# Binary pre-activation convolution block: who makes the last images' additions, and in which order their residuals are laid out

## The chip, the cores and the metric

The kernel runs on one core of one Trainium2 chip. The metric is device time in microseconds (us) of one execution; "the span" is the part of it that the profiler's instructions cover. Engines: TensorE (PE; its weight loads are PEld), VectorE (DVE), ScalarE (ACT), GpSimd (POOL) and SyncE (SP), which here only issues loads and stores; 16 DMA engines move the data.

## What is computed

The input x has 32 images of 128 channels and 32 x 32 pixels, float32. The reference, cut to what matters:

```python
g = group_norm(x, groups=32, eps=1e-5)            # no weights
a = bn(conv(sign(pad(g)), sign(w1)), ...1)        # 2 x 3 taps, padded below and at both sides
y = bn(conv(sign(pad(relu(a))), sign(w2)), ...2)
out = x + relu(y + g)
```

Both batch norms use given means and variances, so each is a scale and a shift per channel. With `rstd` and the mean of the group norm, `g = (x - mean) * rstd`, and the second batch norm's shift and `-mean * rstd` together make `z_bias`; the convolutions are of +1 and -1 (the kernel counts in halves, hence `half_scale`).

## The kernel before

**Layout.** Channels lie on the 128 partitions; an image is a row of 1024 float32 (4 KB) in `xs`, 512 KB in all. All 32 images stay in SBUF: the output is added into `xs` in place and stored from there. Even and odd image rows are handled apart ("parity", `by_parity`): the sums of a convolution lie in PSUM (`acc`) as 512 even and 512 odd columns.

**Stages of image i.** Moments (VectorE, L355) and scalars (GpSimd, L617 to L644) give mean, `rstd`, `y_scale` and `z_bias`. ScalarE writes signs into `planes` (L281), VectorE takes differences of rows (L400), TensorE convolves (L741 for the part that both parities share, L759 for each one's own), ScalarE's threshold (L296) gives the second convolution's signs, and the same again. Then the part that the change touches:

- `residual` (VectorE, L422 to L426): u = sums * y_scale + x, one instruction for each parity, from parity order in PSUM to image order in `u`, a ring of 6 slots (`RING`, slot i mod 6). For image 31 (L411 to L421) it goes by two halves, two instructions each, with the last half of image 30's addition between them.
- `relu` (ScalarE, L323): u = relu(u * rstd + z_bias) in place; image 31 by halves (L319).
- The addition x += u. Odd images up to 25 by an adding DMA from GpSimd's queue (`add_by_dma`, L650). Even images up to 26 by GpSimd in quarters of 256 columns (`add_input`, L664), two at step t = i + 5 and two at t = i + 6, each pair behind a wait for `diffs_ready[1]`, VectorE's differences of an image that is under way in that step. The last `TAIL` = 5 images (27 to 31) are shared: GpSimd takes the first half of images 27 to 30 in two quarters, VectorE the second half (`finish`, L446) and all of image 31.
- The store, from SyncE's queue, in order: whole images 0 to 26 (L236), then halves (L244), each behind a wait for its addition: 27, 28, 29 first half and second half, 30 second and first, 31 first and second.

**Order.** Every engine runs a loop over steps t, written out by hand, and its instructions in that order; waits on semaphores connect the engines, and an instruction that waits holds up all that is queued behind it on its engine. At step t TensorE makes the first convolution of image t and the second of image t - 3, VectorE the residual of image t - 3, ScalarE the relu of t - 4, GpSimd the additions of t - 5 and t - 6. GpSimd's step (L673 to L691) is, in order: `add_by_dma(t - 5)`, the second half of `add_input(t - 6)` at even t, the first half of `add_input(t - 5)`, then scalars. `wait_added(eng, i)` waits until image i's addition is done, as the ring slot may be written again only then.

Of the kernel before, what the change touches and what calls it, by code (L numbers as in the profile page):

```python
# [21 lines left out]
def bass_preact_binary_conv(nc, x, w, prm, out):  # L22
# [28 lines left out]
    TAIL = 5  # L51
# [3 lines left out]
    RING = 6  # L55
    Y_MAX = float(TAPS * C)
# [5 lines left out]
    with ExitStack() as ctx:  # L62
# [74 lines left out]
        conv_done = [sem(f"conv_done{l}") for l in range(L)]  # L137
        u_ready = sem("u_ready")
# [40 lines left out]
        def by_dma(i):  # L179

            return i % 2 == 1 and i < B - TAIL

        def added(i):

            return sum(0 if by_dma(n) else ADDS // HALVES if n >= B - TAIL else ADDS for n in range(i + 1))

        def wait_added(eng, i):

            if by_dma(i):
                eng.wait_ge(x_added[i % RING], 16 * (i // RING + 1))  # L190
            else:
                eng.wait_ge(out_ready, added(i))
# [5 lines left out]
        def even_odd(tile):  # L198

            full = tile.rearrange("p r c -> p (r c)")  # L200
            return bass.AP(full.tensor, full.offset + 1,
                           [list(full.ap[0]), [EROWS * WP, 2], [WP, HR], [1, W]])

# [15 lines left out]
        def _(sp):  # L219
# [14 lines left out]
            for i in range(B - TAIL):  # L234
                wait_added(sp, i)
                sp.dma_start(out_dram[i], xs[:, i, :]).then_inc(stored, 16)  # L236

            def store_half(i, h):
                n = i - (B - TAIL)
                if h == 0 and i < B - 1:  # L240
                    sp.wait_ge(out_ready, added(i))
                else:
                    sp.wait_ge(tail_out, n + (h if i == B - 1 else 0) + 1)
                sp.dma_start(out_dram[i][:, half(h)], xs[:, i, half(h)]).then_inc(stored, 16)  # L244

            for i in range(B - TAIL, B):
                for h in (1, 0) if i == B - 2 else (0, 1):
                    store_half(i, h)
# [3 lines left out]
        def _(act):  # L252
# [58 lines left out]
            def relu(i):  # L311

                if not has(i):
                    return
                act.wait_ge(bias_ready, i // BATCH + 1)
                if i == B - 1:
                    for h in range(HALVES):
                        act.wait_ge(tail_u, h + 1)
                        nc.scalar.activation(u[:, i % RING, half(h)], u[:, i % RING, half(h)], ACT.Relu, bias=z_bias[:, i:i + 1],  # L319
                                             scale=rstd[:, i:i + 1]).then_inc(tail_v, 1)  # L320
                    return
                act.wait_ge(u_ready, i + 1)
                nc.scalar.activation(u[:, i % RING, :], u[:, i % RING, :], ACT.Relu, bias=z_bias[:, i:i + 1],  # L323
                                     scale=rstd[:, i:i + 1]).then_inc(v_ready, 1)
# [13 lines left out]
        def _(dve):  # L338
# [63 lines left out]
            def residual(i):  # L402
# [5 lines left out]
                dve.wait_ge(scal_step, scals(i // BATCH) + SCAL)  # L408
                if i >= RING:
                    wait_added(dve, i - RING)  # L410
                if i == B - 1:  # L411
                    for h in range(HALVES):
                        rows = slice(h * (HR // HALVES), (h + 1) * (HR // HALVES))
                        for e in range(2):
                            ins = nc.vector.scalar_tensor_tensor(
                                out=by_parity(u[:, i % RING, :])[:, e, rows], in0=sums[:, e, :].rearrange("p (r c) -> p r c", c=W)[:, rows],
                                scalar=y_scale[:, i:i + 1], in1=by_parity(image(i))[:, e, rows], op0=ALU.mult, op1=ALU.add)
                        ins.then_inc(tail_u, 1)
                        if h == 0:
                            finish(i - 1)  # L420
                    return  # L421
# [17 lines left out]
            def finish(i):  # L439

                for h in range(0 if i == B - 1 else 1, HALVES):
                    if i == B - 1:
                        dve.wait_ge(tail_v, h + 1)
                    else:
                        dve.wait_ge(v_ready, i + 1)
                    nc.vector.tensor_tensor(xs[:, i, half(h)], xs[:, i, half(h)], u[:, i % RING, half(h)], ALU.add).then_inc(tail_out, 1)  # L446
# [63 lines left out]
            def step(t):  # L510
# [17 lines left out]
                if t == B + 2:  # L528
                    finish(B - 3)
# [12 lines left out]
                if B - TAIL <= t - 4 < B - 3:  # L542
                    finish(t - 4)
                if t == B + 3:
                    finish(B - 1)
# [5 lines left out]
        def _(pool):  # L551
# [93 lines left out]

            def add_by_dma(i):
# [5 lines left out]
            def add_input(i, h0, h1, diffs_done):  # L652

                if not 0 <= i < B - 1 or by_dma(i):
                    return
                if i >= B - TAIL:
                    h1 = min(h1, ADDS // HALVES)
                else:
                    pool.wait_ge(diffs_ready[1], diffs_done)
# [13 lines left out]
            for t in range(END + 1):  # L673
# [8 lines left out]
                if t % 2 == 0:  # L682
                    add_input(t - 6, 2, ADDS, min(t, B))
                add_input(t - 5, 0, 2, min(t, B))
# [114 lines left out]
```

## Time and profile before

| what | value |
|---|---|
| median of 3 runs | 156.11 us (155.77 to 157.27) |
| the profiled execution's own time | 155.71 us |
| its span | 153.9 us |
| mean granted TensorE clock in it | 0.983 |
| busy: PE, DVE, ACT, POOL | 140.5, 137.5, 133.2, 96.8 us |
| DMA | 41.31 MB, mean 268 GB/s |

The profile is one execution. "Busy" is the time in which an engine has an instruction under way. A chain is followed back from the last instruction to what released it at each step. In the rows, L664 is line 664 of the kernel, `out<-in` names the tiles, `x10` counts merged instructions (a merged row's length is from the first's start to the last's end), and the DMA share is the mean busy share of the 16 DMA engines (short stretches can read a little over 1).

### The profile page before, as it was taken

The numbers are of one execution on the slowest core, as the hardware profiler recorded it, in microseconds if no ns is written. First come the engines' busy times: TensorE is split into PE (matmuls) and PEld (weight loads), VectorE is DVE, ScalarE is ACT, GpSimd is POOL, SyncE is SP. The second block draws the span as 40 slices with busy tenths as digits, with TensorE's granted clock in tenths as the row PEclk, the third lists the DMA queues.
The fourth block names the chain that finished last, engine by engine and source line by source line (L and its number), as shares of the span: only waits on it lengthen the run. The fifth ranks groups of instructions, "written<-read, shape, count | busy, mean of one in ns | idle before, by whom it ended". The sixth has DMA issues, their size and how long they took to land.

```text
span 153.9 us, 2336 instructions
## 1 busy us (share of the span) xinstructions
PE 140.5 (91%) x625; PEld 60.4 (39%) x625; DVE 137.5 (89%) x288; ACT 133.2 (87%) x152; POOL 96.8 (63%) x193
## 2 busy tenths in 40 slices
PE   6779999999999999999999999999999999999300
PEld 2224444344444444444444444444444344444100
DVE  2999899999999999999899989999998788877980
ACT  3259757999999999999999999999999999979720
POOL 1776424264598658764778277945876488833990
PEclk9999999999999999999999999999999999999985
DMA  5999999999999999998393919394657729563677
GB/s 160 363 413 416 410 411 407 374 343 333 330 370 294 416 317 348 312 302 303 72 317 77 291 69 268 141 219 192 134 229 171 290 53 300 143 192 136 259 284 275
DMA packets 12396, 41.31 MB, mean 268 GB/s; under 512 B 1504, under 2 KB 1504, under 8 KB 12384
## 3 DMA queue, kind: packets, MB, share of 16 engines
q1 hardware_dynamic: 10368, 34.35, 57.2%
q0 software_dynamic: 1872, 6.82, 23.1%
q8 instruction: 5, 0.08, 0.2%
q14 instruction: 7, 0.06, 0.1%
q10 hardware_dynamic: 144, 0.00, 0.1%
HBM read 17.57 MB, written 16.78 MB: 223 GB/s over the span
## 4 chain that ended last, share of the span: by engine, by line
PE 72%; POOL 8%; DVE 8%; ACT 4%; issue 2%; DMA 2%; POOLq 1%; ACTq 0%; DVEq 0%
PE acc L759 41%; PE acc L741 21%; PE acc L720 10%; POOL xs L664 5%; DVE bn L355 4%; ACT planes L296 2%; DMA xs<-x 2%; DVE u L423 2%; DVE diffs L400 1%; ACT u L323 1%; POOLq L62 1%; ACT planes L281 1%; POOL th L598 0%; DVE stat L364 0%; POOL planes L589 0%
## 5 line engine op out<-in xcount | busy, mean ns | idle before, releaser
L759 PE MATMUL acc<-diffs,w_sign 128*128 128x512 bf16 x324 | 80.0, 383 | 0.1
L664 POOL TENSOR_TENSOR xs<-xs,u 128x256 f32<-128x256 f32 x64 | 48.0, 783 | 26.9 <-DVE diffs L400 15.7
L759 PEld LDWEIGHTS acc<-diffs,w_sign 128*128 128x128 bf16 x324 | 31.0, 97 | 41.4 <-issue 3.9
L400 DVE TENSOR_TENSOR diffs<-planes 128x1088 bf16<-128x1088 bf16 x54 | 38.9, 720 | 6.4 <-ACT planes L296 6.4
L741 PE MATMUL acc<-planes,w_sum 128*128 128x512 bf16 x162 | 44.5, 384 | 0.0
L423 DVE SCALAR_TENSOR_TENSOR u<-acc,y_scale,xs 128x512 f32<-128x512 f32 x62 | 43.4, 742 | 0.3
L355 DVE BATCH_NORM_STATS2 bn<-xs 128x6 f32<-128x512 f32 x64 | 41.8, 664 | 1.5 <-DMA xs<-x 1.5
L281 ACT ACTIVATE planes<-xs,neg_mean 128x1024 bf16<-128x1024 f32 x32 | 36.9, 1152 | 6.1 <-POOL neg_mean L585 5.8
L323 ACT ACTIVATE u<-u,z_bias,rstd 128x1024 f32<-128x1024 f32 x31 | 38.4, 1240 | 0.8 <-DVE u L423 0.8
L296 ACT ACTIVATE planes<-acc,th_bias 128x1024 bf16<-128x1024 f32 x32 | 35.5, 1109 | 1.8 <-PE acc L720 1.5
L309 ACT COPY acc<-acc 128x512 f32<-128x512 f32 x50 | 29.4, 589 | 4.0 <-PE acc L741 3.9
L720 PE MATMUL acc<-planes,w_sign 128*128 128x512 bf16 x120 | 29.1, 383 | 2.0 <-ACT w_sign L263 1.4
L741 PEld LDWEIGHTS acc<-planes,w_sum 128*128 128x128 bf16 x162 | 15.8, 98 | 19.9
L720 PEld LDWEIGHTS acc<-planes,w_sign 128*128 128x128 bf16 x120 | 11.4, 97 | 17.2 <-ACT w_sign L263 1.9
L650 POOL DMA_DIRECT2D xs<-u x13 | 12.1, 934 | 2.5 <-POOL gtmp L623 2.3
L627 POOL TENSOR_TENSOR rstd<-gtmp,neg_half 128x4 f32<-128x4 f32 x8 | 10.3, 1283 | 0.7
L617 POOL TENSOR_TENSOR neg_mean<-gstat,neg_share 128x4 f32<-128x4 f32 (+1 forms) x8 | 1.6, 198 | 11.4 <-DVE gstat L384 11.4
L364 DVE BATCH_NORM_AGGREGATE stat<-bn 128x2 f32<-128x12 f32 x32 | 6.6, 206 | 0.5
L701 PE MATMUL acc<-warm 128*128 128x512 bf16 x16 | 5.6, 529 | 1.2 <-DVE warm L339 1.2
L446 DVE TENSOR_TENSOR xs<-xs,u 128x512 f32<-128x512 f32 x6 | 5.4, 921 | 1.0 <-ACT u L323 1.0
L633 POOL TENSOR_TENSOR mean_shift<-neg_mean,rstd 128x4 f32<-128x4 f32 x8 | 3.4, 428 | 0.6
L701 PEld LDWEIGHTS acc<-warm 128*128 128x128 bf16 x16 | 2.0, 129 | 4.3 <-issue 2.7
(61 smaller groups left out, 44.6 us busy)
## 6 DMA issues: line engine op xcount, KB each, us to landing
xs<-x SPq DMA_DIRECT2D x31, 512.0 KB, 6.1
out<-xs SPq DMA_DIRECT2D x27, 512.0 KB, 3.1
xs<-u POOLq DMA_DIRECT2D x13, 512.0 KB, 5.3
out<-xs SPq DMA_DIRECT2D x10, 256.0 KB, 2.3
w_raw<-w SPq DMA_DIRECT2D x2, 384.0 KB, 6.1
xs<-x SPq DMA_DIRECT2D x2, 256.0 KB, 2.8
prm_sb<-prm ACTq DMA_DIRECT2D x1, 4.0 KB, 2.9
```

The costliest lines, as they stand in the source:

```text
L281: nc.scalar.activation(even_odd(planes[0][:, i % BATCH]), by_parity(image(i)), ACT.Sign, bias=neg_mean[:, i:i + 1]).then_inc(planes_ready[ ...
L296: nc.scalar.activation(even_odd(planes[1][:, q]), acc[0][:, q].rearrange("p e (r c) -> p e r c", c=W), ACT.Sign, bias=th_bias[:]).then_inc ...
L309: nc.scalar.copy(sums[:, 1, :], sums[:, 0, :]).then_inc(seeded[l], 1)
L323: nc.scalar.activation(u[:, i % RING, :], u[:, i % RING, :], ACT.Relu, bias=z_bias[:, i:i + 1], scale=rstd[:, i:i + 1]).then_inc(v_ready, 1)
L355: ins = nc.vector.bn_stats(bn6[:, i % BATCH, h, :], image(i)[:, half(h)])
L400: nc.vector.tensor_tensor(diffs[l][:, q].rearrange("p e r c -> p e (r c)"), even, odd, ALU.subtract).then_inc(diffs_ready[l], 1)
L423: ins = nc.vector.scalar_tensor_tensor(out=by_parity(u[:, i % RING, :])[:, e], in0=sums[:, e, :].rearrange("p (r c) -> p r c", c=W), scala ...
L650: pool.dma_start(image(i), u[:, i % RING, :], accum_op=ALU.add).then_inc(x_added[i % RING], 16)
L664: nc.gpsimd.tensor_tensor(xi, xi, u[:, i % RING, half(h, ADDS)], ALU.add).then_inc(out_ready, 1)
L720: ins = nc.tensor.matmul(acc[0][:, i % 2, e, :], w_sign[:, 0, g * KW + k, :], row[:, :, k:k + W], start=(g + k == 0), stop=(g == 1 and k = ...
L741: ins = nc.tensor.matmul(sums[:, 0, :], w_sum[:, l, k, :], planes[l][:, i % SLOTS[l], EROWS:EROWS + HR, k:k + W], start=(k == 0), stop=(k ...
L759: ins = nc.tensor.matmul(sums[:, e, :], w_sign[:, l, e * KW + k, :], diffs[l][:, q, e, :, k:k + W], start=False, stop=(k == KW - 1), skip_ ...
```

## The change

- The DMA-added images become the odd ones up to 27, and 28. GpSimd adds all four quarters of 29 in one go, and the quarters of image 26's second half no longer wait for VectorE's differences. Image 27, 28 and 30 are no longer halved between GpSimd and VectorE; VectorE adds both halves of 30 and of 31, after image 31's residual.
- For images 30 and 31 (`BASED`) GpSimd computes a base, x * rstd + z_bias, at the end of its steps 30 and 31, in parity order into the image's ring slot. VectorE's residual is then sums * half_scale + base, in parity order in place: one instruction for image 30, one for each half of 31. ScalarE's relu takes no scale or bias there and writes image order into another ring slot (`BRANCH_SLOT`: image 26's for 30, image 30's for 31), for which it waits until image 26 is added.
- The base waits for `z_bias` and for the addition of image i - 6 (24 by GpSimd, 25 by DMA).
- Stores: whole images 0 to 27, halves of 29, first half of 30, whole 28, second half of 30, halves of 31.

```diff
@@ -48,11 +48,13 @@
     PLAIN = 0
     SEEDS = (B - 7, B - 3)
     WARM = 4
-    TAIL = 5
+    TAIL = 3
     LATE = B - 2
     SLOTS = (BATCH, 2)
     DIFFS = (2, BATCH)
     RING = 6
+    BASED = (B - 2, B - 1)
+    BRANCH_SLOT = {B - 2: (B - 6) % RING, B - 1: (B - 2) % RING}
     Y_MAX = float(TAPS * C)
     assert C == P and HALF == 512 and B % BATCH == 0
 
@@ -135,6 +137,7 @@
         shared_done = [sem(f"shared_done{l}") for l in range(L)]
         seeded = [sem(f"seeded{l}") for l in range(L)]
         conv_done = [sem(f"conv_done{l}") for l in range(L)]
+        base_ready = sem("base_ready")
         u_ready = sem("u_ready")
         v_ready = sem("v_ready")
         out_ready = sem("out_ready")
@@ -178,16 +181,20 @@
 
         def by_dma(i):
 
-            return i % 2 == 1 and i < B - TAIL
-
-        def added(i):
-
-            return sum(0 if by_dma(n) else ADDS // HALVES if n >= B - TAIL else ADDS for n in range(i + 1))
+            return i < B - TAIL and (i % 2 == 1 or i == B - 4)
+
+        def on_vector(i):
+
+            return i >= B - 2
+
+        def added(i, h=HALVES - 1):
+
+            return ADDS * sum(not by_dma(n) for n in range(i)) + (h + 1) * ADDS // HALVES
 
         def wait_added(eng, i):
 
             if by_dma(i):
-                eng.wait_ge(x_added[i % RING], 16 * (i // RING + 1))
+                eng.wait_ge(x_added[i % RING], 16 * sum(by_dma(n) for n in range(i % RING, i + 1, RING)))
             else:
                 eng.wait_ge(out_ready, added(i))
 
@@ -200,6 +207,14 @@
             full = tile.rearrange("p r c -> p (r c)")
             return bass.AP(full.tensor, full.offset + 1,
                            [list(full.ap[0]), [EROWS * WP, 2], [WP, HR], [1, W]])
+
+        def sorted_rows(i):
+
+            return u[:, i % RING, :].rearrange("p (e s) -> p e s", e=2)
+
+        def branch(i):
+
+            return u[:, BRANCH_SLOT.get(i, i % RING), :]
 
         def half(h, n=HALVES):
             return slice(h * (PIX // n), (h + 1) * (PIX // n))
@@ -231,21 +246,26 @@
             for i in range(BATCH, B):
                 sp.wait_ge(x_loaded[i % BATCH], 16 * (i // BATCH))
                 sp.dma_start(xs[:, i, :], x_dram[i]).then_inc(x_loaded[i % BATCH], 16)
-            for i in range(B - TAIL):
+            def store(i):
                 wait_added(sp, i)
                 sp.dma_start(out_dram[i], xs[:, i, :]).then_inc(stored, 16)
 
             def store_half(i, h):
-                n = i - (B - TAIL)
-                if h == 0 and i < B - 1:
-                    sp.wait_ge(out_ready, added(i))
+                if on_vector(i):
+                    sp.wait_ge(tail_out, HALVES * (i - (B - 2)) + h + 1)
                 else:
-                    sp.wait_ge(tail_out, n + (h if i == B - 1 else 0) + 1)
+                    sp.wait_ge(out_ready, added(i, h))
                 sp.dma_start(out_dram[i][:, half(h)], xs[:, i, half(h)]).then_inc(stored, 16)
 
-            for i in range(B - TAIL, B):
-                for h in (1, 0) if i == B - 2 else (0, 1):
-                    store_half(i, h)
+            for i in range(B - 4):
+                store(i)
+            store_half(B - 3, 0)
+            store_half(B - 3, 1)
+            store_half(B - 2, 0)
+            store(B - 4)
+            store_half(B - 2, 1)
+            store_half(B - 1, 0)
+            store_half(B - 1, 1)
             sp.wait_ge(stored, 16 * (B - TAIL + TAIL * HALVES))
 
         @block.scalar
@@ -312,13 +332,20 @@
 
                 if not has(i):
                     return
+                if i in BASED:
+                    z = sorted_rows(i).rearrange("p e (r c) -> p e r c", c=W)
+                    if i == B - 1:
+                        act.wait_ge(v_ready, B - 1)
+                        for h in range(HALVES):
+                            rows = slice(h * HR // HALVES, (h + 1) * HR // HALVES)
+                            act.wait_ge(tail_u, h + 2)
+                            nc.scalar.activation(by_parity(branch(i))[:, :, rows], z[:, :, rows], ACT.Relu).then_inc(tail_v, 1)
+                    else:
+                        act.wait_ge(tail_u, 1)
+                        act.wait_ge(out_ready, added(B - 6))
+                        nc.scalar.activation(by_parity(branch(i)), z, ACT.Relu).then_inc(v_ready, 1)
+                    return
                 act.wait_ge(bias_ready, i // BATCH + 1)
-                if i == B - 1:
-                    for h in range(HALVES):
-                        act.wait_ge(tail_u, h + 1)
-                        nc.scalar.activation(u[:, i % RING, half(h)], u[:, i % RING, half(h)], ACT.Relu, bias=z_bias[:, i:i + 1],
-                                             scale=rstd[:, i:i + 1]).then_inc(tail_v, 1)
-                    return
                 act.wait_ge(u_ready, i + 1)
                 nc.scalar.activation(u[:, i % RING, :], u[:, i % RING, :], ACT.Relu, bias=z_bias[:, i:i + 1],
                                      scale=rstd[:, i:i + 1]).then_inc(v_ready, 1)
@@ -406,19 +433,17 @@
                 sums = bank(1, i)
                 dve.wait_ge(conv_done[1], i + 1)
                 dve.wait_ge(scal_step, scals(i // BATCH) + SCAL)
+                if i in BASED:
+                    dve.wait_ge(base_ready, i - BASED[0] + 1)
+                    z = sorted_rows(i)
+                    parts = HALVES if i == B - 1 else 1
+                    for h in range(parts):
+                        cols = slice(h * HALF // parts, (h + 1) * HALF // parts)
+                        nc.vector.scalar_tensor_tensor(out=z[:, :, cols], in0=sums[:, :, cols], scalar=half_scale[:], in1=z[:, :, cols],
+                                                       op0=ALU.mult, op1=ALU.add).then_inc(tail_u, 1)
+                    return
                 if i >= RING:
                     wait_added(dve, i - RING)
-                if i == B - 1:
-                    for h in range(HALVES):
-                        rows = slice(h * (HR // HALVES), (h + 1) * (HR // HALVES))
-                        for e in range(2):
-                            ins = nc.vector.scalar_tensor_tensor(
-                                out=by_parity(u[:, i % RING, :])[:, e, rows], in0=sums[:, e, :].rearrange("p (r c) -> p r c", c=W)[:, rows],
-                                scalar=y_scale[:, i:i + 1], in1=by_parity(image(i))[:, e, rows], op0=ALU.mult, op1=ALU.add)
-                        ins.then_inc(tail_u, 1)
-                        if h == 0:
-                            finish(i - 1)
-                    return
                 for e in range(2):
                     ins = nc.vector.scalar_tensor_tensor(
                         out=by_parity(u[:, i % RING, :])[:, e], in0=sums[:, e, :].rearrange("p (r c) -> p r c", c=W),
@@ -438,12 +463,12 @@
 
             def finish(i):
 
-                for h in range(0 if i == B - 1 else 1, HALVES):
+                for h in range(HALVES):
                     if i == B - 1:
                         dve.wait_ge(tail_v, h + 1)
                     else:
                         dve.wait_ge(v_ready, i + 1)
-                    nc.vector.tensor_tensor(xs[:, i, half(h)], xs[:, i, half(h)], u[:, i % RING, half(h)], ALU.add).then_inc(tail_out, 1)
+                    nc.vector.tensor_tensor(xs[:, i, half(h)], xs[:, i, half(h)], branch(i)[:, half(h)], ALU.add).then_inc(tail_out, 1)
 
             def early_moments(i, h=None):
                 for n in range(2) if h is None else (h,):
@@ -525,8 +550,6 @@
                 if folding:
                     fold(1, *chain)
                     fold(2, *chain)
-                if t == B + 2:
-                    finish(B - 3)
                 residual(t - 3)
                 if t - 2 in range(*SEEDS):
                     late_seed(t - 2)
@@ -539,9 +562,8 @@
                     fold(4, *chain)
                     moments(1, t + AHEAD)
                 aggregate(t + AHEAD)
-                if B - TAIL <= t - 4 < B - 3:
-                    finish(t - 4)
-                if t == B + 3:
+                if t == END - 1:
+                    finish(B - 2)
                     finish(B - 1)
 
             for t in range(END):
@@ -643,6 +665,13 @@
 
                 nc.gpsimd.tensor_tensor(z_bias[:, b * BATCH:(b + 1) * BATCH], mean_shift[:], z_shift[:].to_broadcast([P, BATCH]), ALU.add).then_inc(bias_ready, 1)
 
+            def base(i):
+
+                pool.wait_ge(bias_ready, i // BATCH + 1)
+                wait_added(pool, i - RING)
+                nc.gpsimd.tensor_scalar(sorted_rows(i).rearrange("p e (r c) -> p e r c", c=W), by_parity(image(i)),
+                                        rstd[:, i:i + 1], z_bias[:, i:i + 1], ALU.mult, ALU.add).then_inc(base_ready, 1)
+
             def add_by_dma(i):
 
                 if has(i) and by_dma(i):
@@ -651,11 +680,9 @@
 
             def add_input(i, h0, h1, diffs_done):
 
-                if not 0 <= i < B - 1 or by_dma(i):
-                    return
-                if i >= B - TAIL:
-                    h1 = min(h1, ADDS // HALVES)
-                else:
+                if not has(i) or by_dma(i) or on_vector(i):
+                    return
+                if diffs_done < B:
                     pool.wait_ge(diffs_ready[1], diffs_done)
                 if h0 == 0:
                     pool.wait_ge(v_ready, i + 1)
@@ -679,9 +706,15 @@
                 if spread and t % BATCH == 3:
                     scalars(b, 0, 1)
                 add_by_dma(t - 5)
-                if t % 2 == 0:
-                    add_input(t - 6, 2, ADDS, min(t, B))
-                add_input(t - 5, 0, 2, min(t, B))
+                if t - 5 == B - 3:
+                    add_input(B - 3, 0, ADDS, B)
+                else:
+                    if t % 2 == 0:
+                        add_input(t - 6, 2, ADDS, min(t, B))
+                    if t % 2 == 1:
+                        add_input(t - 5, 0, 2, min(t, B))
+                if t in BASED:
+                    base(t)
                 if spread and t % BATCH == 3:
                     scalars(b, 1, 4)
                 elif spread and t % BATCH == 0:
```

## Rows read from the trace of the kernel before

**Rows 1.** Chain that ended last, by engine; one piece (start, us, what).

```profile
PE 72%; POOL 8%; DVE 8%; ACT 4%; issue 2%; DMA 2%; POOLq 1%; ACTq 0%; DVEq 0%
...
140.88 5.14 POOL xs L664 x6
```

**Rows 2.** Timeline of TensorE, near its end (start, us, engine line operation).

```profile
137.11 1.48 PE L759 MATMUL acc<-diffs,w_sign 128*128 128x512 bf16 x6
...
143.06 0.82 PE L759 MATMUL acc<-diffs,w_sign 128*128 128x512 bf16 x3
```

**Rows 3.** Timeline of GpSimd from 120 us (brackets: idle before, releaser).

```profile
124.64 0.89 POOL L650 DMA_DIRECT2D xs<-u  x1 [0.59 <-POOL gtmp L623]
...
131.72 0.94 POOL L650 DMA_DIRECT2D xs<-u  x1
132.67 1.45 POOL L664 TENSOR_TENSOR xs<-xs,u 128x256 f32<-128x256 f32 x2
136.62 1.41 POOL L664 TENSOR_TENSOR xs<-xs,u 128x256 f32<-128x256 f32 x2 [2.50 <-DVE diffs L400]
140.88 9.22 POOL L664 TENSOR_TENSOR xs<-xs,u 128x256 f32<-128x256 f32 x10 [2.85 <-DVE diffs L400]
```

**Rows 4.** Timeline of VectorE from 131 us.

```profile
134.61 0.72 DVE L400 TENSOR_TENSOR diffs<-planes 128x1088 bf16<-128x1088 bf16 x1
...
144.09 0.68 DVE L446 TENSOR_TENSOR xs<-xs,u 128x512 f32<-128x512 f32 x1
144.68 0.86 DVE L415 SCALAR_TENSOR_TENSOR u<-acc,y_scale,xs 128x256 f32<-128x256 f32 x2
...
147.29 2.23 DVE L446 TENSOR_TENSOR xs<-xs,u 128x512 f32<-128x512 f32 x2
```

**Rows 5.** Busy time by stretch (last two columns: DMA share, GB/s).

```profile
126.00:128.60 2.60, 2.60 (x14) 1.15 (x12) 2.29 (x4) 2.60 (x4) 2.43 (x4) 1.00 1.05 202
...
137.20:138.40 1.20, 1.20 (x7) 0.50 (x6) 0.86 (x2) 1.09 (x2) 0.83 (x2) 1.00 0.06 24
138.40:139.80 1.40, 1.40 (x8) 0.63 (x7) 0.69 (x1) 1.40 (x2) 0.00 (x0) 1.00 0.90 369
139.80:143.00 3.20, 3.20 (x16) 1.41 (x15) 2.92 (x5) 3.16 (x5) 2.12 (x3) 1.00 0.01 4
...
144.40:148.60 4.20, 0.00 (x0) 0.00 (x0) 4.20 (x8) 2.73 (x3) 4.20 (x5) 1.00 0.67 251
148.60:153.00 4.40, 0.00 (x0) 0.00 (x0) 0.92 (x1) 0.00 (x0) 1.50 (x2) 0.50 0.95 355
```

**Rows 6.** DMA queues: packets, MB, share of 16 engines' span.

```profile
q1 hardware_dynamic: 10368, 34.35, 57.2%
q0 software_dynamic: 1872, 6.82, 23.1%
```

**Rows 7.** SyncE's stores, and landing of the eight adding DMAs from 70 us.

```profile
127.01 0.33 SPq L236 DMA_DIRECT2D out<-xs  x1
...
137.73 0.33 SPq L236 DMA_DIRECT2D out<-xs  x1
...
DMA to landing us min/median/max: 4.5/4.6/6.3
```

**Rows 8.** Timeline of ScalarE from 134 us: the relus of images 27 and 28.

```profile
137.79 1.24 ACT L323 ACTIVATE u<-u,z_bias,rstd 128x1024 f32<-128x1024 f32 x1
...
140.45 1.24 ACT L323 ACTIVATE u<-u,z_bias,rstd 128x1024 f32<-128x1024 f32 x1
```

**Rows 9.** Groups by line: shapes, count | busy us, mean ns | idle before.

```profile
L619 POOL TENSOR_SCALAR gtmp<-gstat 128x4 f32<-128x4 f32 x8 | 1.5, 193 | 0.7
...
L591 POOL CAST planes<-neg_sign 128x64 bf16<-128x64 f32 x1 | 0.3, 297 | 0.0
...
L423 DVE SCALAR_TENSOR_TENSOR u<-acc,y_scale,xs 128x512 f32<-128x512 f32 x14 | 9.8, 744 | 0.3
...
L415 DVE SCALAR_TENSOR_TENSOR u<-acc,y_scale,xs 128x256 f32<-128x256 f32 x4 | 1.7, 471 | 0.0
```

## The prediction

> **What bounds the kernel now.** I read the chain that ended last first [rows 1]. TensorE carries 72% of it, and its last matmuls end at 143.06 + 0.82 = 143.88 us [rows 2]. From 140.88 us on the chain is GpSimd's quarter additions. So the time is made by two parts: a TensorE part up to 143.9 us, and a tail of 10 us in which outputs are finished and stored. The diff touches only the tail, so the question is what ends last there.
>
> In GpSimd's timeline [rows 3] the reader is to see one block of ten quarter additions from 140.88 to 150.10, because image 26's second half waits for the differences of image 31 (2.85 us idle) and images 27 to 30 queue behind it. A quarter takes 0.71 us where two stand alone (1.41), 0.92 on average in the block (9.22), beside VectorE's own additions, which stretch too, from 0.68 to 1.1 [rows 3, 4]. The last two stores (image 31) have their data at 149.5 [rows 4], but stand in SyncE's queue behind image 30's first half, which waits for GpSimd.
>
> Then the DMA engines, by stretches [rows 5]. They are nearly idle from 139.8 to 143.0 (share 0.01), two thirds busy from 144.4 to 148.6 and full from 148.6 to 153.0 (0.95); that is the end of the last store, 0.9 us ahead of the span's end. The page's queues price a transfer: 57.2% of 153.9 us for 34.35 MB is 2.56 us a MB, 1.34 us for a plain 512 KB store; 23.1% for 6.82 MB is 5.21 us a MB, 2.73 us for an adding DMA of 512 KB [rows 6]. The stretches agree: an add alone holds the engines (share 1.05) at 202 GB/s for 2.6 us, a store alone moves at about 370 [rows 5]. A store issued at 127.01, in the middle of an add, does not raise the rate before 128.6 [rows 5, 7]: add and store share the same time, they don't overlap. Check on the tail: six images (26 to 31) from 143.0 need 6 x 1.34 = 8.0 us, ending at 151.1; they end at 153.0, so only 1.9 us of DMA time stand free there, beside the 3.2 us before.
>
> **The change part by part.** *GpSimd* loses six quarters (images 27, 28, 30) and gains two (29): ten become six, and image 26's second half no longer waits for the differences. It gains two 1024-element bases and two DMA issues of 0.94 us [rows 3]. In order of its queue: image 24's additions end at 134.12; base of 30; image 26's first half, still behind the differences of image 30, 136.62 to 138.03; base of 31, which also waits for image 25's DMA (its store leaves at 137.73, so it has landed [rows 7]; a landing after 138.05 would hold all that is queued behind); the add of 27; 26's second half; the add of 28; four quarters of 29.
>
> What a base costs no row shows. Upper end: it is as slow as four two-operand quarters, 4 x 0.71 = 2.84 us. Lower end: it costs nothing, since the DMA behind it must wait for image 27's relu anyway, which ends at 137.79 + 1.24 = 139.03 [rows 8], and 138.05 + 1.0 is still hidden. Between them: a cast of 64 elements takes 0.30 us and an operation on 4 elements 0.19 [rows 9], which is 1.7 ns an element and would make 1.9 us. A base reads one tensor in place of two, so I take half of the four quarters, 1.42 us. The Trainium skill (GPSIMD Engine Reference, section "Performance versus the Vector engine", 3.1) lays the two-operand rate on two reads that share one port, and gives 1.03 cycles at 1.2 GHz for a light one-operand body. An estimate from it is 0.88 + 0.19 = 1.07 us, by which the sum below would be 0.4 us lower; the two-operand part fits the trace, 0.19 us and 2.1 ns an element [rows 9]; the one-operand rate no row here shows.
>
> So the base of 30 runs from 134.12 to 135.55, in the idle time before 136.62: free. It may stretch VectorE's differences (134.61 to 135.33) by the 0.5 us that additions show when they meet [rows 3, 4]; TensorE wants those only at 137.11 [rows 2], so that is hidden. The base of 31 runs from 138.05 to 139.47, and the add of 27 is issued at 139.5, 0.45 us after the 139.05 that the relu of 27 alone would allow. An issue comes to transfers 1.4 us later (124.64 to 126.0 [rows 3, 5]). The first add's bytes move from 140.9. Image 26 is finished at 140.45 + 1.42 = 141.9 (142.3 before), the add of 28 is issued at once (relu of 28 ends at 141.69 [rows 8]), and image 29 is done by 143.5 + 4 x 0.72 = 146.4, or 147 where VectorE's additions run beside it.
>
> *VectorE* loses three halves (27, 28, 29) and gains one (30). Its residual of 30 becomes one instruction: from 256 to 512 elements costs 0.744 - 0.471 = 0.273 us [rows 9], so 1024 cost 0.744 + 0.546 = 1.29 us; each half of image 31 becomes one instruction of 0.74 in place of two (0.86 [rows 4]). It starts them when TensorE is done: 30 at about 142.6, 31 at 143.95 in place of 144.68, ending at 145.4. Both bases are long ready, so that wait costs nothing. *ScalarE's* relu of 30 follows at 143.95 to 145.2, and its new wait for image 26's additions (141.9) is over, so nothing behind it (the relu of 31) waits longer; that it now writes rows of alternating parity I cost at nothing, as the DMA backlog below covers it. Then four halves on VectorE: two beside GpSimd at 1.05 to 1.1, two free at 0.68: 145.4 + 2.15 + 1.4 = 148.9. The engines' last addition comes at 148.9 in place of 150.1, 1.2 us earlier.
>
> *DMA* pays for it. Two adds of 2.73 us join six images of 1.34: 5.46 + 8.04 = 13.5 us, all of it from 140.9 on (image 25's store is through at 139.8 [rows 5]). Is there a gap in it? The add of 27 moves to 143.6 and has landed at about 144.2; image 26's store and the add of 28 then run to 147.7; by that time the stores of 27, both halves of 29 and the first half of 30 are issued (SyncE waits for 27's landing, then for GpSimd and VectorE: 144.2 to 147.4), 3.4 us more, up to 151.1. The store of 28 needs its add landed (148.3) and 0.7 us of lead (137.73 to 138.4 [rows 5, 7]): 149.0, well before 151.1. The last three halves follow it in SyncE's queue, and their data stand ready from 148.9 at the latest. No gap, so the transfers end at 140.9 + 13.5 = 154.4, and 0.9 us later the span: 155.3 us, 1.4 above 153.9.
>
> The profiled execution took 155.71 us, 1.81 around its span, so this is 157.1; the median of the three runs is 0.4 above that execution, which gives **157.5 us** against 156.11, 0.9% slower. About 1% (1.56 us) is what a measurement of this kernel can tell from no change. Ends: with the base hidden, 0.45 less, 157.0. With the base at 2.84, the base of 30 ends at 136.96 and moves the additions of 26 by 0.4, the base of 31 ends at 141.3, the add starts 1.8 later: 159.3.
>
> **The rivals.**
> *Faster: the adds hide beside the stores* and the end is VectorE's 148.9. A store issued at 137.73 was through at 139.8, 2.1 us later [rows 5, 7]; issued at 149.0 the last would be through at 151.1, span 152.0, **154.2 us** (-1.2%). For it: the engines do finish earlier, and the DMA engines had 5 us free. Against it: share 1.05 in an add alone, and a store behind it that did not move.
> *Slower: one DMA engine falls behind in an add.* The add issued at 131.72 let its store go only at 137.73, 6.0 us later, and another took 6.3; the other six in the quiet stretch took 4.5 to 4.6 (extremes and median in [rows 7]; the issue in [rows 3]). From 137.2 to 138.4 the share was 0.06, one engine of sixteen still moving 1.2 us after the others [rows 5]. In the tail before there is no add, and with gaps a late engine catches up; after, there are two adds and no gap, so all later stores on that engine are 1.25 us late: **158.7 us** (+1.7%). Two of eight adds, with two adds: 2/8 to nearly 4/9. It decides as soon as the store queue has no free time left. The Trainium skill (DMA: Bandwidth & Descriptors, section "Latency and other measured facts") says that two of the engines are usually slower, and guesses that GpSimd's descriptor rings cause it. By that rule every add would pay, here 1.25 us; the trace shows it in two of eight.
> *Slower: the base is as slow as two-operand additions*, **159.3 us** (+2.0%). For it: the cast, with one operand, is already at 1.7 of the additions' 2.1 ns an element [rows 9]; against it: one operand fewer.
> That the change doesn't do what it says would show as GpSimd still last; its queue above ends at 147, so I give it nothing.
>
> **How the numbers follow.** Forecast 0.52, of which 0.11 is more than 1% slower (a base over about 1.65 us); late engine 0.28 (0.26 slower); slow base 0.08, all slower; faster rival 0.12 (0.10 faster, the rest within 1%). Faster 0.10; slower 0.11 + 0.26 + 0.08 = 0.45; the rest 0.45. The range reaches up to the slow base, 159.3, and down to 155.3, between forecast and faster rival; outside it are most of the faster case and the late engine together with a slow base, under 0.2. The likeliest case alone spans 157.0 to 158.2.
>
> **What would show it.** Right: DMA share near 1 without a gap from about 141 us to the last store; two adds issued at about 139.5 and 141.9; VectorE's last addition near 149 and GpSimd's near 147; TensorE's end unchanged at 143.9; the span ending over 6 us behind the last addition, not 3.8 as before. Wrong: a share below 0.8 after 144, or an end within 4 us of VectorE's last addition (faster rival); a base of over 2 us, or an add issued after 140.5 (slow base); one engine's share, 0.06, alone at the end (late engine).

## The result, and the profile after

The changed kernel takes 158.62 us (median of 20 runs, 157.25 to 159.14) against 157.13 for the kernel before in 20 runs: ratio **1.0087**, 95% interval 1.0067 to 1.0107. The forecast was 157.5 over 156.11, 1.0089. The change makes the kernel slower, clear of noise, by a little under 1%. Two of the first three runs of the kernel before, from which the forecast took its 156.11, lay lower than most of its 20, so the ratio is the number to compare, not the time.

The profiled execution took 157.77 us with a span of 155.7, 1.8 above the one before. Not all of that is the change's: 0.58 us are there when the tail begins. TensorE's last matmuls (its timeline after; start, us, operation) end at 141.65 + 2.81 = 144.46 against 143.88 [rows 2], since those of image 0 had started at 8.77 in place of 8.17; over the profiles here this end lies anywhere from 143.8 to 145.6, in no order of the kernels. So I measure each profile's **tail**, from the end of TensorE's last matmul to the end of the span: 10.02 us before, 11.24 after, 1.22 more.

```profile
141.65 2.81 PE L792 MATMUL acc<-diffs,w_sign 128*128 128x512 bf16 x12
```

GpSimd's timeline, which answers to [rows 3] (L672 is a base, L679 an adding DMA, L691 quarters):

```profile
134.87 1.20 POOL L672 TENSOR_SCALAR u<-xs,rstd,z_bias 128x1024 f32<-128x1024 f32 x1 [0.18 <-POOL xs L691]
137.36 1.41 POOL L691 TENSOR_TENSOR xs<-xs,u 128x256 f32<-128x256 f32 x2 [1.29 <-DVE diffs L427]
138.76 1.20 POOL L672 TENSOR_SCALAR u<-xs,rstd,z_bias 128x1024 f32<-128x1024 f32 x1
139.91 0.90 POOL L679 DMA_DIRECT2D xs<-u  x1
140.54 1.72 POOL L691 TENSOR_TENSOR xs<-xs,u 128x256 f32<-128x256 f32 x2
142.56 0.87 POOL L679 DMA_DIRECT2D xs<-u  x1 [0.31 <-ACT u L350]
145.59 3.67 POOL L691 TENSOR_TENSOR xs<-xs,u 128x256 f32<-128x256 f32 x4 [2.16 <-ACT u L350]
```

The block of ten quarters is gone, and a base takes 1.20 us. But image 29's four quarters wait 2.16 us for ScalarE's relu and end at 149.26. VectorE's timeline shows why (L427 differences, L442 the residuals with base, L471 its additions; compare [rows 4]):

```profile
140.65 2.20 DVE L427 TENSOR_TENSOR diffs<-planes 128x1088 bf16<-128x1088 bf16 x1 [2.01 <-ACT planes L316]
142.78 1.39 DVE L448 SCALAR_TENSOR_TENSOR u<-acc,y_scale,xs 128x512 f32<-128x512 f32 x2
144.09 2.58 DVE L442 SCALAR_TENSOR_TENSOR u<-acc,half_scale,u 128x1024 f32<-128x1024 f32 x3
146.60 3.81 DVE L471 TENSOR_TENSOR xs<-xs,u 128x512 f32<-128x512 f32 x4
```

The differences of image 31 take 2.20 us where others take 0.72: they begin while GpSimd makes the two quarters of image 26 (140.54 to 142.26), which no longer wait for them, and end 0.6 us after these. The residuals behind them are late too; e1 below shows by how much.

The DMA engines, by stretches (last two columns: share and GB/s; compare [rows 5]), and the queues ([rows 6]):

```profile
139.20:141.20 2.00, 2.00 (x10) 0.87 (x9) 0.55 (x1) 2.00 (x4) 2.00 (x3) 1.00 0.00 0
141.20:143.80 2.60, 2.60 (x13) 1.14 (x12) 2.60 (x3) 1.55 (x2) 1.93 (x3) 1.00 1.05 200
143.80:149.80 6.00, 0.66 (x3) 0.10 (x1) 6.00 (x8) 3.34 (x4) 3.67 (x4) 0.78 1.01 301
149.80:150.20 0.40, 0.00 (x0) 0.00 (x0) 0.40 (x2) 0.00 (x0) 0.00 (x0) 0.50 0.38 133
150.20:154.90 4.70, 0.00 (x0) 0.00 (x0) 0.21 (x1) 0.00 (x0) 0.00 (x0) 0.50 1.00 386
```
```profile
q1 hardware_dynamic: 10080, 34.35, 56.5%
q0 software_dynamic: 2160, 7.87, 26.3%
```

From the first late add's bytes at 141.2 the engines are full to the end, but for 0.4 us: 13.7 us for work priced at 13.5 (the queues give the same prices: 26.3% of 155.7 us for 15 adds is 2.73 us each). The gap at 149.8 is small, but it says something: the queue had run dry, so in this execution what followed it waited for an engine, not for DMA time.

### The profile page after: what moved, and what is told of

The parts are those of the page before. It is cut to its first block, busy times and chain, and to the rows that moved or that the text cites. A ratio compares the mean times of both kernels' runs of the same rounds, so it can differ in the third digit from the quotient of the medians.

```text
span 155.7 us, 2331 instructions
## 1 busy us (share of the span) xinstructions
PE 141.5 (91%) x625; PEld 60.6 (39%) x625; DVE 137.8 (88%) x283; ACT 132.4 (85%) x152; POOL 96.7 (62%) x193
## 3 DMA queue, kind: packets, MB, share of 16 engines
q0 software_dynamic: 2160, 7.87, 26.3%
## 4 chain that ended last, share of the span: by engine, by line
PE 73%; DVE 11%; issue 4%; ACT 3%; DMA 2%; POOL 2%; DVEq 1%; SPq 0%; ACTq 0%; POOLq 0%
PE acc L792 40%; PE acc L774 20%; PE acc L753 12%; DVE bn L382 3%; DVE u L448 2%; DMA xs<-x 2%; DVE xs L471 2%; DVE u L442 2%; ACT planes L316 1%; DVE diffs L427 1%; ACT u L350 1%; ACT planes L301 1%; DVEq L64 1%; POOL th L620 0%; DVE stat L391 0%
## 5 line engine op out<-in xcount | busy, mean ns | idle before, releaser
L691 POOL TENSOR_TENSOR xs<-xs,u 128x256 f32<-128x256 f32 x60 | 44.2, 771 | 25.0 <-DVE diffs L427 11.6
L427 DVE TENSOR_TENSOR diffs<-planes 128x1088 bf16<-128x1088 bf16 x54 | 40.9, 759 | 7.7 <-ACT planes L316 7.6
L448 DVE SCALAR_TENSOR_TENSOR u<-acc,y_scale,xs 128x512 f32<-128x512 f32 x60 | 41.9, 740 | 0.2
L350 ACT ACTIVATE u<-u,z_bias,rstd 128x1024 f32<-128x1024 f32 x30 | 37.2, 1239 | 1.5 <-DVE u L448 1.5
L679 POOL DMA_DIRECT2D xs<-u x15 | 13.8, 923 | 2.8 <-POOL gtmp L645 2.3
L734 PE MATMUL acc<-warm 128*128 128x512 bf16 x16 | 6.6, 602 | 1.2 <-DVE warm L366 1.2
L471 DVE TENSOR_TENSOR xs<-xs,u 128x512 f32<-128x512 f32 x4 | 3.8, 1010 | 0.0
```

The source lines that it names most:

```text
L427: nc.vector.tensor_tensor(diffs[l][:, q].rearrange("p e r c -> p e (r c)"), even, odd, ALU.subtract).then_inc(diffs_ready[l], 1)
L448: ins = nc.vector.scalar_tensor_tensor(out=by_parity(u[:, i % RING, :])[:, e], in0=sums[:, e, :].rearrange("p (r c) -> p r c", c=W), scala ...
L679: pool.dma_start(image(i), u[:, i % RING, :], accum_op=ALU.add).then_inc(x_added[i % RING], 16)
L691: nc.gpsimd.tensor_tensor(xi, xi, u[:, i % RING, half(h, ADDS)], ALU.add).then_inc(out_ready, 1)
```

## The experiments

Theory A: the DMA time of the two added transfers sets the end. Rival B: the held-up differences do, by way of the last additions. Then the parts of the change one by one, and a version that follows from the answers. Ratios are to the kernel before in runs on the same chip: e1, e2, e2b and e5 on one, e3, e4, e6 and e7 on a second, e8 and e9 on a third. Tails are from one profile each, to about 0.1 us; they leave out where TensorE's part ended.

| kernel | ratio (95% interval) | tail, us |
|---|---|---|
| before | 1 | 10.02 |
| changed | 1.0087 (1.0067 to 1.0107) | 11.24 |
| e1 wait for the differences put back | 1.0117 (1.0081 to 1.0154) | 11.10 |
| e2 without the adds of 27 and 28 | 1.0047 (1.0019 to 1.0075) | 10.39 |
| e2b without the add of 28 | 1.0077 (1.0044 to 1.0110) | 11.27 |
| e5 a third adding DMA | 1.0257 (1.0225 to 1.0289) | 13.70 |
| e3 bases alone | 0.9983 (0.9959 to 1.0007) | 9.92 |
| e4 dealing alone | 1.0191 (1.0157 to 1.0225) | 12.69 |
| e6 wait back and no add of 28 | 0.9969 (0.9942 to 0.9995) | 9.33 |
| e7 one add, halves as before | 0.9903 (0.9867 to 0.9938) | 8.58 |
| e8 as e7, without bases | 0.9919 (0.9891 to 0.9948) | 8.54 |
| e9 as e7, without the wait | 0.9951 (0.9919 to 0.9982) | 9.14 |

**e1: the wait put back.**

```diff
-                if diffs_done < B:
+                if h1 - h0 < ADDS:
                     pool.wait_ge(diffs_ready[1], diffs_done)
```

> The changed kernel with one wait put back: GpSimd's additions of image 26's second half wait for VectorE's differences of image 31 again. Both theories: those differences fall from 2.20 us to about 0.73, and VectorE's residuals of 29 to 31 start about 1.4 us earlier. Theory A (DMA time sets the end): the ratio to the kernel before stays at that of the changed kernel, 1.0087, or falls by the short gap in the DMA share at 149.8 to 150.2 us, so 1.005 to 1.010. Rival B (the held-up differences set the end, by way of the last additions at 150.4 us): the end falls by the same 1.2 to 1.4 us, ratio 1.001 or less.

VectorE's timeline and the DMA stretch of e1:

```profile
141.20 0.73 DVE L427 TENSOR_TENSOR diffs<-planes 128x1088 bf16<-128x1088 bf16 x1 [2.02 <-ACT planes L316]
...
143.72 2.73 DVE L442 SCALAR_TENSOR_TENSOR u<-acc,half_scale,u 128x1024 f32<-128x1024 f32 x3 [0.47 <-PE acc L792]
146.36 3.28 DVE L471 TENSOR_TENSOR xs<-xs,u 128x512 f32<-128x512 f32 x4
```
```profile
141.60:155.20 13.60, 3.40 (x16) 1.30 (x14) 7.53 (x10) 5.15 (x7) 5.44 (x7) 0.73 1.00 308
```

The differences are back at 0.73. Counted from TensorE's end (145.00 here), the residual of 29 starts 1.48 us earlier than in the changed kernel, that of 30 only 0.91, as it then waits for TensorE, and the last addition ends 4.64 us behind that end in place of 5.95. The gap in the DMA share is gone, and the end stays: 13.6 us at share 1.00. The ratio lies a little above A's bounds, with an interval that reaches into them; B's 1.001 is well outside, so the held-up differences are not the only cause.

**e5: a third add.**

```diff
+                    if i == B - 4:
+                        pool.dma_start(spare[:], u[:, i % RING, :], accum_op=ALU.add).then_inc(spare_added, 16)
```

> The changed kernel with a third adding DMA of 512 KB, issued right behind that of image 28 and added into a spare tile that nothing reads; the end waits for it. Theory A: the full queue takes its 2.73 us, less the gap of about 0.4 us that it fills: 2.2 to 2.8 us more than the changed kernel, ratio 1.023 to 1.027. Rival B (and any theory by which adding DMAs hide beside stores): under 1 us more (GpSimd's issue of 0.9 us), ratio 1.009 to 1.015.

The tail grows by 2.46 us for one more add of 2.73, as A says: full queue, less the gap. The engines end where they did (GpSimd's last addition 4.80 us behind TensorE's end in both), so the end moved with the DMA time alone. Adds do not hide beside stores:

```profile
141.60:152.20 10.60, 3.19 (x15) 1.19 (x13) 9.15 (x10) 4.83 (x6) 6.42 (x8) 0.75 1.04 249
152.20:157.60 5.40, 0.00 (x0) 0.00 (x0) 0.00 (x0) 0.00 (x0) 0.00 (x0) 0.50 1.01 385
```

**e2 and e2b: adds left out**, from image 27 on in e2 (`FIRST_LEFT_OUT = B - 5`), image 28 in e2b (`B - 4`).

```diff
-                if has(i) and by_dma(i):
+                if has(i) and by_dma(i) and i < FIRST_LEFT_OUT:
...
-            if by_dma(i):
+            if by_dma(i) and i >= FIRST_LEFT_OUT:
+                eng.wait_ge(v_ready, i + 1)
+            elif by_dma(i):
```

> The changed kernel without the two late adding DMAs: u is not added to x in images 27 and 28, their stores wait for the relu. It leaves out 5.46 us of DMA time. Theory A: the DMA queue is no longer full, the end comes about 2.7 us behind VectorE's last addition (near 150), so 2 to 2.6 us earlier than in the changed kernel: ratio 0.992 to 0.997. Rival B: engines end as late as before, so the end moves by under 0.5 us: ratio 1.006 to 1.009.

> The changed kernel with the adding DMA of image 28 alone left out (27's stays). It leaves out 2.73 us of DMA time. Theory A: the engines' end takes over before the 2.73 us are all gained, so 1.5 to 2.6 us earlier than in the changed kernel: ratio 0.992 to 0.999. Rival B: ratio 1.006 to 1.009.

Here A missed. Less DMA work by 2.73 us gave nothing in e2b, by 5.46 us 0.4% in e2. B's range holds e2b and nearly e2, but e1 had ruled B out: neither theory does alone. The stretches of e2b, then GpSimd's and SyncE's timelines:

```profile
140.60:145.90 5.30, 3.22 (x15) 1.22 (x13) 5.30 (x6) 3.76 (x5) 1.97 (x4) 1.00 1.00 290
145.90:149.50 3.60, 0.00 (x0) 0.00 (x0) 3.60 (x5) 1.10 (x2) 2.72 (x3) 0.90 0.23 86
149.50:154.30 4.80, 0.00 (x0) 0.00 (x0) 0.27 (x1) 0.00 (x0) 0.00 (x0) 0.50 1.00 380
```
```profile
144.94 3.67 POOL L694 TENSOR_TENSOR xs<-xs,u 128x256 f32<-128x256 f32 x4 [3.33 <-ACT u L353]
```
```profile
148.64 0.33 SPq L261 DMA_DIRECT2D out<-xs  x1
```

The DMA engines are now free from 145.9 to 149.5, and still six stores come at once: GpSimd ends image 29 at 148.61, SyncE sends its second half at 148.64, and only behind that, in its fixed order, the first half of 30, the whole of 28 and the last three halves. That is seven halves, 3.5 images by 1.34 us, 4.7 us of DMA that cannot start earlier. In the changed kernel 149.29 (the store behind GpSimd's 149.26), the 0.86 us from issue to transfers that e2b shows (148.64 to 149.50) and 4.7 us give 154.85, and its last bytes moved at 154.9: **a second bound in the same place** as the full queue.

By the traces e2's gain is this bound's too, not the DMA time's. Without an add of 27 to issue, GpSimd starts image 26's quarters 0.64 us earlier against TensorE's end, they hold the differences up less (1.24 us in place of 2.20), and image 29 ends at 147.75, 3.84 us behind TensorE's end in place of 4.80. The DMA engines, at share 0.16 before that, again carry the same stores behind it:

```profile
144.08 3.67 POOL L694 TENSOR_TENSOR xs<-xs,u 128x256 f32<-128x256 f32 x4 [3.31 <-ACT u L353]
```
```profile
148.60:153.40 4.80, 0.00 (x0) 0.00 (x0) 0.30 (x1) 0.00 (x0) 0.00 (x0) 0.50 1.00 382
```

**e6: both at once.** The wait of e1 and the left-out add of e2b.

> Both of the single steps that gave nothing, together: the wait for the differences of image 31 put back, and the adding DMA of image 28 left out (u is not added to x in image 28). Two bounds at one place (DMA time, and the five stores that SyncE still has to send when GpSimd has finished image 29, 4.7 us of DMA): each step alone takes one away, both together bring the end about 2 us forward of the changed kernel, ratio 0.993 to 0.998. Rival (a third thing holds the end, and the two steps are beside the point): ratio 1.005 or more, as with either alone.

(The stores are six, as above, not five; the 4.7 us are right.) 0.9969, inside the expected 0.993 to 0.998; the tail is 1.9 us shorter than the changed kernel's, where either step alone gave 0.14 and nothing. Two bounds, then, and no third within that distance. GpSimd's end of image 29 and the DMA stretches of e6:

```profile
145.23 3.23 POOL L694 TENSOR_TENSOR xs<-xs,u 128x256 f32<-128x256 f32 x4 [1.23 <-ACT u L353]
```
```profile
148.50:149.30 0.80, 0.00 (x0) 0.00 (x0) 0.80 (x2) 0.00 (x0) 0.00 (x0) 1.00 0.02 5
149.30:154.10 4.80, 0.00 (x0) 0.00 (x0) 0.91 (x2) 0.00 (x0) 0.00 (x0) 0.62 1.00 382
```

The second bound ends e6 as well, only earlier. From GpSimd's end of 29 to the last bytes it is 5.6 to 5.7 us in the changed kernel, e2, e2b, e4 and e6, but 7.3 in e1 and 8.0 in e5, where the full queue binds alone. No run changed SyncE's order by itself.

**e3 and e4: the parts alone.** e3 is the kernel before with `base`, the residuals and relus in parity order and the other ring slots; e4 the changed kernel with `BASED` empty and the old residual and relu of 30 and 31.

> The kernel before with the bases alone: GpSimd makes x * rstd + bias of images 30 and 31, residuals and relus as in the changed kernel, additions dealt as before. Theory (the dealing, not the bases, costs the time): both bases fit into GpSimd's idle times, its ten quarter additions still end last, ratio 0.998 to 1.003. Rival (the bases cost, through GpSimd's queue or VectorE's differences beside it): ratio 1.005 or more.

> The changed kernel without the bases: residuals and relus of 30 and 31 as before the change, additions dealt as after it. Theory (the dealing costs the time): ratio 1.005 to 1.011, like the changed kernel; the adding DMA of 27 leaves some 0.3 us earlier, as no base stands before it. Rival (the bases cost): ratio 1.003 or less.

The bases alone can't be told from no change, as expected: GpSimd's ten quarters still end last. Dealing alone costs 1.9%, more than the whole change and outside both expectations. GpSimd's and VectorE's timelines and the DMA stretches of e4:

```profile
147.68 3.07 POOL L683 TENSOR_TENSOR xs<-xs,u 128x256 f32<-128x256 f32 x1
```
```profile
147.69 2.48 DVE L463 TENSOR_TENSOR xs<-xs,u 128x512 f32<-128x512 f32 x4
```
```profile
142.00:150.60 8.60, 3.21 (x15) 1.22 (x13) 8.17 (x13) 5.41 (x6) 6.14 (x6) 0.89 1.03 273
150.60:152.30 1.70, 0.00 (x0) 0.00 (x0) 0.00 (x0) 0.00 (x0) 0.83 (x2) 0.50 0.03 8
152.30:157.10 4.80, 0.00 (x0) 0.00 (x0) 0.00 (x0) 0.00 (x0) 0.00 (x0) 0.50 1.00 382
```

A quarter of image 29 on GpSimd takes 3.07 us: VectorE's four additions (2.48 us, back to back at 0.62) pass it, and it ends 0.6 us behind them. The store of 29's second half comes only after one more quarter, the DMA engines stand idle for 1.7 us, and the same 4.7 us of stores follow. In the changed kernel the two engines' additions took turns (four quarters in 3.67 us, four halves in 3.81). The bases, worth nothing in e3, are worth 1.45 us of tail here, nearly all of it (1.42 us) in GpSimd's later end of image 29.

**e7: one add only.** An adding DMA for image 27 fits the 3.2 us in which the DMA engines stood idle before [rows 5]; 28 to 30 are halved between GpSimd and VectorE as before, 31 is VectorE's; wait and bases stay; stores in the order in which halves are ready; `TAIL` is 4.

```diff
-            return i < B - TAIL and (i % 2 == 1 or i == B - 4)
+            return i < B - TAIL and i % 2 == 1
...
-                if diffs_done < B:
+                if i < B - TAIL:
                     pool.wait_ge(diffs_ready[1], diffs_done)
...
-                if t - 5 == B - 3:
-                    add_input(B - 3, 0, ADDS, B)
+                if t - 5 >= B - TAIL:
+                    add_input(t - 5, 0, 2, B)
```

> A version meant to be faster than both: only image 27's addition goes to a DMA (it fits the 3.2 us in which the DMA engines stand idle), images 28 to 30 are halved between GpSimd and VectorE, the wait for the differences stays, the bases stay, stores in order of readiness. From the rows: VectorE's last addition some 1 us ahead of GpSimd's last one in the kernel before, last bytes 1.5 to 2 us earlier than there: ratio 0.986 to 0.992. If the bound is elsewhere: 0.997 or more.

**0.9903** (0.9867 to 0.9938): faster than both. GpSimd's and VectorE's last blocks, and the DMA stretch:

```profile
142.04 6.87 POOL L691 TENSOR_TENSOR xs<-xs,u 128x256 f32<-128x256 f32 x8 [0.66 <-DVE diffs L423]
```
```profile
146.44 3.62 DVE L467 TENSOR_TENSOR xs<-xs,u 128x512 f32<-128x512 f32 x4
```
```profile
141.70:152.80 11.10, 3.33 (x16) 1.26 (x13) 8.37 (x11) 5.08 (x6) 6.87 (x8) 0.89 0.99 331
```

One add and six images are 2.73 + 8.04 = 10.8 us; they take 11.1 at share 0.99, without a gap. By this trace the DMA time is the bound here.

**e8 and e9: what e7 needs.** e8 takes the bases out of it, e9 the wait (`if i < B - TAIL and diffs_done < B`).

> The faster version without the bases (residuals and relus of images 30 and 31 as in the kernel before). If DMA time alone sets its end: the adding DMA of 27 leaves 0.3 us earlier, ratio 0.986 to 0.991. If the engines' last additions still count (VectorE's and GpSimd's additions take turns, so a later VectorE block holds a GpSimd quarter up, as in the run of the dealing alone): ratio 0.993 or more.

> The faster version without the wait for the differences of image 31 ahead of image 26's second half. If DMA time alone sets its end: ratio 0.988 to 0.993, as with the wait. If the held-up differences (0.73 to 2.2 us) push the residuals, and so the last stores, behind the DMA queue: 0.8 to 1.4 us later, ratio 0.995 to 1.000.

e8's ratio lies between its two expectations and can't be told from e7's, and the tails agree (8.54 and 8.58 us); the bases are not needed. e9 has the 2.19 us differences again, a gap in its DMA share (0.87 from 148.5 to 152.9) and 0.56 us more tail, with a ratio at the low end of the second expectation, but its interval overlaps e7's: that the wait pays there is likely, not settled.

## Why the prediction was right, and the step that missed

- **The DMA sum held.** Predicted: first added bytes at 140.9, 13.5 us of work, the last at 154.4. Measured, with the 0.58 us of the late start taken off: 140.6, 13.7, 154.3. e1 and e5 show that this time counts. That the total came within 0.1 us is partly luck: the start was 0.3 us early, and the gap, which the sum did not have, gave most of that back.
- **The base** cost 1.20 us, not 1.42; the two-operand price (2.84) is out, and the rival of the slow base falls with it. The estimate from the Trainium skill (GPSIMD Engine Reference, section "Performance versus the Vector engine", 3.1), 1.07, lay nearer than mine. But the base did not hold up the add of 27 at all, where the sum has 0.45 us for that. The add was issued 0.30 us after the relu of 27 both in the changed kernel (139.61 to 139.91) and in e4, which has no base (140.36 to 140.66), and in both 4.55 us ahead of TensorE's end. So the sum's 139.5 came near the measured 139.3 by luck: the wait from the relu to the issue, which it put at nothing (139.03 to 139.05), stood in for the base. The 0.3 us that the expectations of e4 and e8 gave for leaving the base out did not come, for the same reason. The relu of 27 in the changed kernel, then the relu and the add in e4:

```profile
138.37 1.24 ACT L350 ACTIVATE u<-u,z_bias,rstd 128x1024 f32<-128x1024 f32 x1
```
```profile
139.12 1.24 ACT L342 ACTIVATE u<-u,z_bias,rstd 128x1024 f32<-128x1024 f32 x1
140.66 0.88 POOL L671 DMA_DIRECT2D xs<-u  x1 [1.30 <-ACT u L342]
```

- **The step that failed is the engines' end**: "the engines' last addition comes at 148.9 in place of 150.1, 1.2 us earlier". It came at 146.60 + 3.81 = 150.41, less 0.58 is 149.8: 0.3 us earlier. I had priced the dropped wait as time gained for GpSimd, and had let VectorE's differences stretch only beside the first base (0.5 us, hidden). Beside image 26's quarters they took 1.47 us longer, and those of 31 have VectorE's last residuals queued right behind them; e1 took that back by the wait alone, 1.31 us of the last addition. The Trainium skill (SBUF — State Buffer, section "SBUF: two separate sides") has a rule that leads to it: VectorE with two SBUF inputs and a GpSimd operation that reads SBUF shut each other out, and whichever starts first keeps the ports to its end. The trace agrees that they shut each other out: two quarters and the differences, 1.41 and 0.73 us alone, take 2.31 us together (140.54 to 142.85). Of who goes first it shows less: the differences waited for both quarters, and in e4 a quarter that by the trace began 0.01 us ahead of VectorE's four additions ended 0.6 us after them.
- **"No gap" missed by a little**: 0.4 us at 149.8, as GpSimd ended image 29 at 149.26 (148.7 without the late start) and not by 147. I took SyncE's order as harmless because the queue was full. e2b shows that behind that one half the order holds back 4.7 us of stores, which ends where the full queue ends. The price came out right although I had not seen this second bound, because it happened to lie no later than the one that I had: luck, not reasoning.
- **The signs** were met in part. The span ends 5.3 us behind the last addition, not over 6, and the share of 0.38 at the gap is by the letter a sign of the faster rival (below 0.8 after 144); e5 settles that it is not.
- **The faster rival** (adds hide beside stores) is out by e5. **The late engine** did not show: share 0.01 from 154.9 on, and the add of 28 landed after 6.8 us, with the stores of images 26 and 27 issued at 142.28 and 144.55 beside it, near the 6.4 that the working has.

What stays open: why GpSimd's quarters and VectorE's additions take turns in one kernel and one is passed four times in another. No run here varied only that.

## What to carry to other kernels

Price moved work on the engine that receives it, DMA included: an adding DMA is not free because no compute engine does it, it took 2.73 us of all sixteen engines where a store takes 1.34, and what it takes beyond an idle stretch is paid at the end. One add with the last additions halved as before made the kernel 1% faster (e7), two with the new dealing 0.9% slower; e7 differs from the changed kernel in the wait and the order of stores too, so not all of that is the add's. When undoing one suspect gives nothing, and undoing the other gives nothing, undo both before believing that neither matters. And before dropping a wait between two engines, ask what it kept apart.

## What was not expected of the hardware

VectorE's difference of 1088 elements, 0.73 us alone, took 2.20 us when it began beside two GpSimd additions, and 0.73 again with the wait; a GpSimd quarter of 0.71 us took 3.07 beside four VectorE additions. A one-operand GpSimd operation on 1024 float32 elements with a multiply and an add took 1.20 us, while four two-operand additions of 256 elements, 0.71 us each, would make 2.84.
